# Mixture-of-experts tail of a four-block network: expert tiles of 256 and of 128 slots, more load buffers, last sums by batch

## What was changed

The experts get 9 tiles of 256 slots (as before) and then 21 of 128. Experts and places of the 128-slot tiles are found in a fourth phase, after the sixth tile's output. There are eight pack buffers instead of four and six row buffers instead of four. A tile's expert and place stand side by side and are loaded into two registers by one group of instructions. At the end the results are loaded by batch (8 loads on two queues). For five batches TensorE multiplies them with diagonal matrices of the gate weights and sums the two in PSUM, and VectorE adds that to x; VectorE does the three other batches alone. Every batch is stored by itself. A few semaphores are shared to make room.

```diff
-NT = 2 * TOK // SLOT + EXPERTS - 1
+FULL = 9
+HALVES = (2 * TOK - FULL * SLOT + EXPERTS * (P - 1)) // P
+NT = FULL + HALVES
 ROW = DM + 4
 EMPTY = EXPERTS * TOK
 ZEROS = (EMPTY + SLOT) * ROW // P // 15
 MOE_SET = 15
-WB = 4
+WB, XB = 8, 6
 YB, NAMES = 5, 7
-PHASES = ((0, 5), (5, 2), (7, NT - 7))
+PHASES = ((0, 5), (5, 2), (7, FULL - 7), (FULL, HALVES))
+V_SHARES = 15 * len(PHASES) + 2
...
+WEIGHED = (1, 3, 5, 6, 7)
+BY_VECTOR = (1, 3)
...
+def parts(n):
+    return 2 if n < FULL else 1
...
+        def pack_landed(n):
+            i, k = n % WB, n // WB + 1
+            if i < 4:
+                return sem(f"w_landed{i}"), 16 * k
+            if i < 6:
+                return sem(f"ctx_landed{i - 4}"), 16 * (BATCH // 2 + k)
+            return sem(f"k_staged0{i - 6}"), 64 * BATCH // 2 + 16 * k
+        def rows_landed(n):
+            i, k = n % XB, n // XB + 1
+            if i < 4:
+                return sem(f"xg_landed{i}"), 16 * k
+            return sem(f"k_staged1{i - 4}"), 64 * BATCH // 2 + 16 * k
...
-            def load_weights(n):
-                e = sp.value_load(tile_expert[0:1, n:n + 1], min_val=0, max_val=EXPERTS - 1)
+            def of_tile(n):
+                e, r = nc.values_load_multi_w_load_instructions(tile_info[0:1, n, :], (mybir.EngineType.SP,), min_val=0,
+                                                                max_val=EMPTY)[1]
+                return nc.s_assert_within(e, 0, EXPERTS - 1), r
+            def load_weights(n, e):
                 if n >= WB:
                     sp.wait_ge(sem("y_ready"), n - WB + 1)
                 sp.dma_start(wbuf[n % WB][:, :], t["moe_pack"][ds(e, 1)].rearrange("o p n -> (o p) n"))\
-                  .then_inc(sem(f"w_landed{n % WB}"), 16)
-            def load_rows(n):
-                r = sp.value_load(tile_place[0:1, n:n + 1], min_val=0, max_val=EMPTY)
-                if n >= 4:
-                    sp.wait_ge(sem("xg_turned"), n - 3)
-                    sp.wait_ge(sem("named"), 2 * n - 6)
-                sp.dma_start(xg[n % 4][:, :, :], sorted_rows[ds(r, SLOT), :].rearrange("(i p) c -> p i c", p=P))\
-                  .then_inc(sem(f"xg_landed{n % 4}"), 16)
+                  .then_inc(pack_landed(n)[0], 16)
+            def load_rows(n, r):
+                if n >= XB:
+                    sp.wait_ge(sem("xg_turned"), n - XB + 1)
+                    sp.wait_ge(sem("named"), 2 * (n - XB) + 2)
+                sp.dma_start(xg[n % XB][:, 0:parts(n), :],
+                             sorted_rows[ds(r, parts(n) * P), :].rearrange("(i p) c -> p i c", p=P))\
+                  .then_inc(rows_landed(n)[0], 16)
             sp.wait_ge(sem("attended"), 4 * BATCH)
             sp.wait_ge(sem("tiles_set"), 2)
-            load_weights(0)
+            info = [of_tile(n) for n in range(4)]
+            load_weights(0, info[0][0])
             for i in range(2):
                 sp.wait_ge(sem(f"rows_sorted{i}"), 64 * 3)
             for n in range(2):
-                load_rows(n)
-            load_weights(1)
-            for n in range(2, WB):
-                load_weights(n)
-                load_rows(n)
+                load_rows(n, info[n][1])
...
-                load_rows(n)
-                load_weights(n)
+                if n == FULL:
+                    sp.wait_ge(sem("tiles_set"), 8)
+                e, r = of_tile(n)
+                load_rows(n, r)
+                load_weights(n, e)
...
-            load_sums(0)
-            load_sums(2)
...
+            for b in range(0, BATCH, 2):
+                load_sums(sp, b)
+            for b in range(BATCH):
+                sp.wait_ge(sem("x_final"), summed(b + 1))
+                sp.dma_start(out_tiles[:, 2 * b:2 * b + 2, :], x3d[:, 2 * b:2 * b + 2, :]).then_inc(sem("stored"), 16)
+            sp.wait_ge(sem("stored"), 16 * BATCH)
...
-                for i in range(2):
+                for i in range(parts(n)):
...
-                    act.activation(hid[n % 2][:, ch, :], bank[ch][:, 0:SLOT],
+                    act.activation(hid[n % 2][:, ch, 0:parts(n) * P], bank[ch][:, 0:parts(n) * P],
...
+            act.wait_ge(sem("v_step"), V_SHARES + 4)
+            for n, b in enumerate(WEIGHED):
+                for i in range(2):
+                    for j in range(2):
+                        if b not in BY_VECTOR:
+                            act.activation(diagonal[:, n, i, j, :], ident[:, :], ACT.Copy,
+                                           scale=weight[:, 2 * b + i, j:j + 1]).then_inc(sem("a_diagonal"), 1)
...
+                size, known = (P if last else SLOT), min(phase, len(KNOWN) - 1)
...
-                dve.tensor_scalar(tile_expert[:, cols], passed[:, 0, 0:tiles], EXPERTS - 1.0, None, ALU.min)\
+                dve.tensor_scalar(tile_info[:, cols, 0], passed[:, 0, 0:tiles], EXPERTS - 1.0, None, ALU.min)\
...
-                dve.tensor_scalar(tile_place[:, cols], passed[:, 2, 0:tiles], float(EMPTY // SLOT), float(SLOT),
+                dve.tensor_scalar(tile_info[:, cols, 1], passed[:, 2, 0:tiles], float(EMPTY // size), float(size),
...
+            def add_sums(b):
+                wait_sums(dve, b)
                 for j in range(2):
-                    dve.tensor_tensor(xb, xb, y_in[k][:, :, j, :], ALU.add).then_inc(sem("x_final"), 1)
+                    for i in range(2):
+                        xb = x3d[:, 2 * b + i, :]
+                        ins = dve.scalar_tensor_tensor(xb, batch_sums(b)[:, i, j, :], weight[:, 2 * b + i, j:j + 1], xb,
+                                                       ALU.mult, ALU.add)
+                    ins.then_inc(sem("x_final"), 1)
                     if j == 0:
-                        dve.wait_ge(sem("x_final"), 2 * n + 1)
-            def add_sums(n, k):
-                dve.wait_ge(sem(f"block_landed{k}"), 32)
-                for j in range(2):
-                    for i in range(BT * k, BT * k + BT):
-                        xb = x[:, i * P:(i + 1) * P]
-                        ins = dve.scalar_tensor_tensor(xb, y_in[k][:, i - BT * k, j, :], weight[:, i, j:j + 1], xb,
-                                                       ALU.mult, ALU.add)
-                    if j == 0:
-                        ins.then_inc(sem("x_final"), 1)
-                        dve.wait_ge(sem("x_final"), 2 * n + 1)
-                ins.then_inc(sem("x_final"), 1)
+                        dve.wait_ge(sem("x_final"), summed(b) + 1)
+            def add_weighed(n, b):
+                dve.wait_ge(sem("y_weighed"), n + 1)
+                xb = x[:, b * SEQ:(b + 1) * SEQ]
+                dve.tensor_tensor(xb, bank[SUM_BANKS[n]][:, 0:SEQ], xb, ALU.add).then_inc(sem("x_final"), 1)
...
+                if n == 4:
+                    count_tiles(3)
+                if n == 5:
+                    name_tiles(3)
...
-                    mm(bank[ch][:, 0:SLOT],
-                       wbuf[n % WB][:, ch * P:(ch + 1) * P], xg_t[n % 2][:, :]).then_inc(sem("hid_done"), 1)
+                    mm(bank[ch][:, 0:parts(n) * P], wbuf[n % WB][:, ch * P:(ch + 1) * P],
+                       xg_t[n % 2][:, 0:parts(n) * P]).then_inc(sem("hid_done"), 1)
...
+            keep_busy(26, bank[4])
+            for n, b in enumerate(WEIGHED):
+                if b in BY_VECTOR:
+                    pe.wait_ge(sem("v_const"), V_CONST + 4 * n + 4)
+                else:
+                    pe.wait_ge(sem("a_diagonal"), 4 * (n - len(BY_VECTOR)) + 4)
+                wait_sums(pe, b)
+                for i in range(2):
+                    for j in range(2):
+                        ins = mm(bank[SUM_BANKS[n]][:, i * P:(i + 1) * P], diagonal[:, n, i, j, :],
+                                 batch_sums(b)[:, i, j, :], start=(j == 0), stop=(j == 1))
+                ins.then_inc(sem("y_weighed"), 1)
```

More of the change, by code:

```diff
@@ L63 @@
 QUERY_BANKS = (0, 1, 6)
+SUM_BANKS = (0, 1, 2, 3, 6)
 C_SLOTS = 18
@@ L123, in paired, with scattered, last_of @@
         body(Step(it, 2, count), Step(it, 3, count))
+def parts(n):
+    return 2 if n < FULL else 1
+def scattered(n):
+    return 16 * sum(parts(i) for i in range(n % YB, n + 1, YB))
+def last_of(i):
+    return NT - 1 - (NT - 1 - i) % YB
 def is_step(s, n):
@@ L206, in flamingo @@
         before = sb("before", [P, EXPERTS, EXPERTS])
-        count = sb("count", [P, len(PHASES), EXPERTS])
+        count = sb("count", [P, len(KNOWN), EXPERTS])
         whole = sb("whole", [P, 4, EXPERTS])
@@ L215, in flamingo @@
         passed = sb("passed", [P, 3, NT])
-        tile_expert = sb("tile_expert", [P, NT], U32)
-        tile_place = sb("tile_place", [P, NT], U32)
+        tile_info = sb("tile_info", [P, NT, 2], U32)
         zeros = sb("zeros", [P, ZEROS])
@@ L296, in flamingo @@
         wbuf = [sb(f"wbuf{i}", [P, PACK], scope=d) for i in range(WB)]
-        xg = [sb(f"xg{i}", [P, 2, ROW], scope=d) for i in range(4)]
+        xg = [sb(f"xg{i}", [P, 2, ROW], scope=d) for i in range(XB)]
         xg_t = [sb(f"xg_t{i}", [P, SLOT], scope=d) for i in range(2)]
```

(155 more changed lines are left out.)

1 line of the change is left out of this document (added).

## The computation

```python
gates = xf @ gate_w + gate_b                    # 2048 tokens x 8 experts
scores, idx = jax.lax.top_k(gates, 2)
g = jax.nn.softmax(scores, axis=-1)
Wte = zeros((T, E)).at[arange(T)[:, None], idx].add(g)
def body(acc, p):
    w1e, b1e, w2e, b2e, we = p                  # 128x512, 512, 512x128, 128
    h = jax.nn.gelu(xf @ w1e + b1e, approximate=False)
    y = h @ w2e + b2e
    return (acc + we[:, None] * y, None)
x = x + tanh(g_ffn[1]) * scan(body, ...)
```

## Baseline

| | |
|---|---|
| time, median of 3 runs | 385.59 us (384.33 to 385.92) |
| profiled execution: time / span | 384.77 us / 383.0 us |
| granted TensorE clock, mean | 0.94 |
| busy: PE / DVE / ACT / POOL | 317.0 / 258.7 / 203.0 / 171.5 us |
| 310 to 358 us: DMA | 10.29 MB, mean 214 GB/s |
| 325 to 340 us: PE busy, DMA share | 15.00 of 15.00 us, 0.82 |

### Its profile

The page is one execution under the profiler, slowest core; times in us unless marked ns, Lnnn a source line. Parts: engine busy times, 40 slices in busy tenths (PEclk is TensorE's granted clock), DMA queues, the critical chain, the costliest instruction groups (busy, mean ns, idle before and its releaser), DMA issues.

```text
span 383.0 us, 7565 instructions
## 1 busy us (share of the span) xinstructions
PE 317.0 (83%) x2407; PEld 247.1 (65%) x2407; DVE 258.7 (68%) x850; ACT 203.0 (53%) x422; POOL 171.5 (45%) x305
## 2 busy tenths in 40 slices
PE   5799934767788899999999999898799899999800
PEld 4588722113336787787877777664498799999700
DVE  4688985989949889697979788756556232222216
ACT  2377826549236676656666665574244335444404
POOL 6558655405535012235445362734647545454510
PEclk9699985869999999999999999999999999999975
DMA  7867535540100110001111110003855877876155
GB/s 197 290 243 303 221 59 78 94 101 2 42 1 21 33 33 22 21 22 51 25 46 41 39 48 18 22 9 92 255 181 154 274 245 214 248 222 222 42 181 161
DMA packets 30619, 43.77 MB, mean 114 GB/s; under 512 B 5075, under 2 KB 24086, under 8 KB 30198
## 3 DMA queue, kind: packets, MB, share of 16 engines
q1 hardware_dynamic: 25798, 35.71, 32.2%
q0 software_dynamic: 3008, 6.23, 5.1%
q10 hardware_dynamic: 1776, 1.38, 1.2%
HBM read 21.99 MB, written 15.01 MB: 97 GB/s over the span
## 4 chain that ended last, share of the span: by engine, by line
PE 38%; DVE 17%; POOL 16%; issue 16%; DMA 10%; SPq 1%; ACT 1%; POOLq 0%; DVEq 0%
PE bank L1498 34%; POOL y_rows L694 10%; DMA k_all<-k_hi 4%; DVE nmax L1228 3%; POOL k_all L318 2%; DMA y_in<-y_rows 2%; DVE xn L972 2%; POOL sorted_rows L639 1%; DMA sorted_rows<-token_row,place 1%; DMA xg<-sorted_rows 1%; PE bank L1812 1%; DVE x L1045 1%; POOL x L580 1%; DMA x<-in_x 1%; PE bank L1827 1%
## 5 line engine op out<-in xcount | busy, mean ns | idle before, releaser
L879 ACT ACTIVATE probs<-bank 128x512 f32<-128x512 f32 x128 | 71.0, 596 | 43.9 <-PE bank L1498 43.4
L1228 DVE TENSOR_REDUCE nmax<-bank 128x2 f32<-128x512 f32 x128 | 81.8, 680 | 4.4 <-PE bank L1498 3.7
L890 ACT ACTIVATE hid<-bank,wbuf 128x256 f32<-128x256 f32 x92 | 39.2, 474 | 49.6 <-PE bank L1498 49.6
L694 POOL DMA_INDIRECT y_rows<-yout,to_row x46 | 44.0, 958 | 39.1 <-DVE yout L1444 30.5
L1498 PE MATMUL bank<-q_st,k_quad 128*128 128x256 f32 x256 | 55.5, 306 | 0.8 <-ACT probs L879 0.7
L1498 PE MATMUL bank<-k_quad,q_st 128*128 128x256 f32 x256 | 52.9, 289 | 2.1 <-DVE nmax L1228 1.3
L1498 PEld LDWEIGHTS bank<-q_st,k_quad 128*128 128x128 f32 x256 | 38.2, 190 | 11.9 <-ACT probs L879 11.2
L1498 PE MATMUL bank<-xg_t,wbuf 128*128 128x256 f32 x184 | 44.0, 382 | 2.3 <-DMA wbuf<-in_moe_pack 2.1
L1498 PE MATMUL bank<-wbuf,hid 128*128 128x128 f32 x368 | 45.0, 276 | 0.5 <-DVE yout L1444 0.5
L1498 PEld LDWEIGHTS bank<-wbuf,hid 128*128 128x128 f32 x368 | 43.0, 192 | 0.8 <-DVE yout L1444 0.7
L1498 PEld LDWEIGHTS bank<-k_quad,q_st 128*128 128x128 f32 x256 | 39.2, 190 | 5.2 <-DVE nmax L1228 3.1
(11 more groups left out here) (259 smaller groups left out, 596.0 us busy)
## 6 DMA issues: line engine op xcount, KB each, us to landing
wbuf<-in_moe_pack SPq DMA_DIRECT2D x23, 578.0 KB, 4.3
sorted_rows<-zeros SPq DMA_DIRECT2D x15, 572.0 KB, 4.1
k_quad<-k_all SPq DMA_DIRECT2D x64, 48.0 KB
xg<-sorted_rows SPq DMA_DIRECT2D x23, 132.0 KB, 3.5
ctx_in<-in_ctx SPq DMA_DIRECT2D x8, 128.0 KB, 2.2
x<-in_x SPq DMA_DIRECT2D x4, 256.0 KB, 4.6
k_all<-k_hi SPq DMA_DIRECT2D x16, 64.0 KB
k_all<-k_lo SPq DMA_DIRECT2D x16, 64.0 KB
```

Of the source, the lines that this page charges most:

```text
L694: pool.indirect_dma_start(out=y_rows[:, :], out_offset=bass.IndirectOffsetOnAxis(ap=to_row[n % NAMES][:, i:i + 1], axis=0), in_=yout[n % Y ...
L879: act.activation(probs[quad % 2][:, j, :, :], bank[2 + j % 2][:, :] .rearrange("p (r s) -> p r s", r=2), ACT.Exp, scale=SC1)\
L890: act.activation(hid[n % 2][:, ch, :], bank[ch][:, 0:SLOT], ACT.Gelu, bias=wbuf[n % WB][:, B1P + ch:B1P + ch + 1]).then_inc(sem("gelued"), 1)
L1228: dve.tensor_reduce(nmax[m.par][:, gp, qt, :, j], bank[QUERY_BANKS[u % 3]][:, :].rearrange("p (r s) -> p r s", r=2), AX.X, ALU.max, negate ...
```

## Timing with the edit

The kernel now needs 1.1% less time.

The changed kernel takes 381.0 us (median of 4 runs, 378.8 to 381.58) against 385.58 us before: ratio 0.989, 95% interval 0.985 to 0.993, so 4.6 us faster. The forecast was 371.5 us. The profiled execution took 380.7 us with a span of 377.6 us.

What follows compares the result with a forecast made beforehand. The prediction took DMA transfers to bound the half tiles: 385.6 - 13.1 (TensorE) + 5 (transfers) - 3 (end) - 2 (last tile) = 372.5, less 1 for register load and earlier pack: 371.5 us, range 366 to 379.

Steps and rivals of the forecast that it cites:

- Seven half tiles less on TensorE, 13.1 us: Expert phase: 39 half tiles of TensorE work instead of 46, 1.87 us each, saving 13.1 us if TensorE stays the limit.
- The transfers take back 2 to 8 us, say 5: 128-slot tiles: about 708 KB each makes DMA the limit at 2.1 to 2.4 us, costing 2 to 8 us over 20 tiles.
- The slices that the forecast read as 100 to 250 GB/s at six or seven tenths: Expert phase before the change: DMA slices with small packets, against 310 to 390 GB/s in slices where a pack streams.
- Eight buffers give a lead of 2 to 3 us: Half tiles: loads run ahead, but places are known only after the sixth tile, so the lead is about 2 to 3 us.
- The end, 3 us from sums by batch: After the last scatter: only one batch's product, add and smaller store follow the last landing, about 3 us less.
- The last tile, 2 us: Last expert tile: one scatter instead of two and a shorter last output save about 2 us.
- The joint register load, part of 1 us: Loading a tile's registers: the better load, together with the eighth tile's earlier pack, may give another 1 us.
- the earlier pack of the eighth tile: Eighth expert tile: its pack comes earlier; with the better register load this may give another 1 us.
- The way to a slower kernel that the forecast named, 2.8 us a tile: Half tiles: seven more packs and queueing rows and scatters cost 19 us, ending near 387 us; chance of slower 0.03.

## Afterwards

### Why the prediction was wrong

The main cause: the 128-slot tiles are paced by SyncE, which for each tile loads two registers and issues two transfers one after the other, 2.34 us on average, while TensorE needs only 1.89. With one register less per small tile (the expert's number kept fixed) SyncE needed 1.61 us and the kernel took 373.04 us instead of 381.0; with half of every small tile's pack left out, and SyncE's work untouched, packs still went out every 2.3 us, the small tiles still took 2.38 us each, and the kernel took 378.73.

- **Seven half tiles less on TensorE, 13.1 us: right as a potential.** A small tile costs TensorE 1.89 us where nothing is late. From tile 8 to the last hidden layer TensorE alone would need 3.73 + 2.79 + 19 x 1.89 = 42.4 us (the step that still holds a large tile's output took 2.79), before it took 52.3. Nearly all the rest of the 13.1 us lies in the last tile, 2.8 us.
- **The transfers take back 2 to 8 us, say 5: the step that failed.** The forecast took the bytes on the DMA engines for the limit, 2.1 to 2.4 us a tile, and didn't ask what SyncE's own series costs. The measured 2.34 us lies in that range by luck, for another reason, and this misled: with TensorE waiting for packs and the DMA engines nine tenths busy, everything looked as argued. With one register the DMA engines moved 394 GB/s and TensorE's steps were mostly 1.89 us; whether they would do that with packs of changing experts no run shows. (The slices that the forecast read as 100 to 250 GB/s at six or seven tenths are 85 to 266 GB/s at four to eight, while tiles were worked off.) SyncE's 1.15 us an issue stood in the trace before, in the one place where it had to catch up (294.40, 295.55, 296.72 us), and wasn't read.
- **Eight buffers give a lead of 2 to 3 us: there was none.** The first small tile's rows could be issued at 304.37 us, after a wait of 3.8 us for its name, when TensorE was about 1.4 us from needing them, and TensorE turned them at 307.82 us, 2 us late. A series slower than its user builds up no stock, so the extra buffers had nothing to hold. In place of 5 us the tiles lost 10.3 (52.7 us measured from tile 8 to the last hidden layer, less the 42.4): 2.1 at the change of size, 8.2 to the cadence. With the small tiles named one tile earlier the kernel took 375.65 us.
- **The end, 3 us from sums by batch: too much.** 1.4 us by the traces; the new end put alone into the old kernel gave 1.4 to 3.5 us by times and 0.5 by its trace. The last three batches land nearly together, and from the last add to the end of the span it is 3.2 us, before 2.7, though the last store is smaller.
- **The last tile, 2 us: too little.** It gave 4.2, but 2.8 of that is TensorE's shorter work on the last tile, which belongs to the 13.1 already counted: the forecast counted its shorter last output twice.
- **The joint register load, part of 1 us: next to nothing.** SyncE needed 2.32 us a tile before and 2.34 on average after. The other part, the earlier pack of the eighth tile, was right: TensorE had waited 1.5 us for that pack and no longer does, and up to tile 8 the kernel gained 1.3 us.

With the measured terms: 385.6 - 9.9 (tiles, as TensorE could) - 4.2 (last tile) - 1.4 (end) - 1.3 (up to tile 8) + 10.3 = 379.1 us, and 1.0 us for the later first tile of the profiled execution, against 381.0 measured. The way to a slower kernel that the forecast named, 2.8 us a tile, wasn't reached.

The Trainium skill, "DMA: Bandwidth & Descriptors", section "Latency and other measured facts", gives `tensor_load` a floor of about 600 ns. The traces don't agree: the instruction with which SyncE reads its registers stands in them as TENSOR_LOAD, and one register took 0.28 us (median of the 20 in the kernel with one register less, none above 0.30), two in one load 0.49 us. The load is less than half of the gap that it leaves in SyncE's series: between one tile's pack and the next tile's rows lie 0.80 us with one register and 1.48 with two.

### What to carry to other kernels

When tiles are halved, what is paid once a tile isn't: the register loads and the issues of the queue engine as much as the bytes of the weights. Measure the cadence of the issuing engine where it runs back to back, and compare it with the new tile time before the bandwidth. Buffers ahead help only if the loader is faster than the user, or starts earlier; an earlier start is then worth its full length.

### What the runs showed that was not expected

- **A busy share near one didn't mean that the DMA engines set the pace.** From 320 to 350 us the kernel after showed 9 tenths nearly throughout at 321 GB/s, and with half the bytes of every pack, at 186 GB/s, a small tile took as long. With one register, and all packs from one place in memory, the same engines gave 394 GB/s (310 to 340 us) at hardly more. The landing time told more: 5.1 us in the first case, 7.2 in the second, where SyncE issued faster than the packs were used. The Trainium skill, "DMA: Bandwidth & Descriptors", section "Specifications", names a fabric ceiling of 435 GB/s and a limit of about 358 GB/s a core from HBM; the measured 394 lies above the second, with one core at work.
- **Half the bytes took as long to issue.** 0.33 us and the same gaps, for a pack of 578 KB as for half a pack of 289.
- **Equal code before the tiles was up to 3.5 us apart.** The same scatter of sorted rows, ahead of the first tile, began between 256.6 and 260.1 us in five traces whose kernels are the same up to there.
